# Linear attention sums taken over the normalised input instead of over values

## The chip, the cores and the metric

The kernel runs on one core of one Trainium2 chip. The metric is the time of one execution on the device in microseconds (us); lower is better. Everything is float32.

## What is computed

The reference is a two-layer network with adaptive layer norms. Only the start of its first layer is touched by the change: a linear attention with 16 heads of 16 columns over B = 2 batches of 2048 tokens of 256 columns. The modulation rows `sa`, `ca` come from a small matrix product.

```python
h = _layernorm(x, axis=-1) * (1 + ca) + sa
q = (h @ Wq.T + bq).reshape(B, N, H, HD)
k = (h @ Wk.T + bk).reshape(B, N, H, HD)
v = (h @ Wv.T + bv).reshape(B, N, H, HD)
q = jax.nn.relu(q)
k = jax.nn.relu(k)
kv = jnp.einsum('bnhd,bnhp->bhdp', k, v)
k_sum = k.sum(axis=1)
denom = jnp.einsum('bnhd,bhd->bnh', q, k_sum)
ctx = jnp.einsum('bnhd,bhdp->bnhp', q, kv)
out = (ctx / jnp.maximum(denom, EPS_DENOM)[..., None]).reshape(B, N, C)
```

After it come a layer norm with residual, a mixture of 8 experts with two chosen per token, a second layer with softmax attention, and a product-key memory.

## The kernel before, in words

The program is a chain of stages, each a block in which the engines run their own instruction streams, held together by semaphores; a stage begins when all engines have left the one before. In order: modulation, sums of the linear attention (`stage_linear_attention_sums`), its application with norms and router logits (`stage_linear_attention_apply`), routing, experts, combination with the second layer's projection, attention, memory.

The 4096 tokens are 32 tiles of 128, in NG = 8 groups of G = 4 tiles; groups 0 to 3 are batch 0, groups 4 to 7 batch 1. The input x stays on chip (`x_res`).

**The sums stage, per group g.** VectorE takes layer norm statistics (L253, L256), ScalarE the root (L322), VectorE the reciprocal (L261), the normalising itself in four operations (L264), then scale (L270) and shift (L277) into `a_h`, one buffer. TensorE transposes h (L350), ScalarE copies the result into `a_hT` (L326). TensorE forms the queries (L360), which ScalarE takes through bias and relu (L332), and SyncE stores h (L236) and q (L238) in device memory. For each tile, TensorE forms keys and values together, 512 columns (L378); VectorE adds the bias (L285) and takes the maximum with 0 of the key half (L287); TensorE then multiplies keys by values for the sums (L369): for each half c of 128 key columns once against the 128 values of the same half and once against a column of ones. After a group's last tile VectorE adds the sums out of PSUM to `kvsum` (L292).

The order is written out by hand. VectorE of group g does: statistics of g+1, tile 0, normalising of g+1, tile 1, scale, tile 2, shift, tile 3, the add into `kvsum`. TensorE does: keys and values of tile s, then sums of tile s-1; after the last tile's, the transposes of g+1, the last sums, the queries of g+1.

**The apply stage.** The heads' blocks of `kvsum` are cut out (`b_kvd`, L528). Per group SyncE loads q and h, the function `weights` there issues three loads of one expert's weights (`wg`, `wu`, `wd`, L484), and SyncE stores h2 (L477), for which it waits on VectorE. TensorE forms the context (L666, L668), VectorE divides by the denominators (L554 to L558), norms follow. The experts stage waits for all weights.

**The attention stage** of the second layer starts with memsets: GpSimd's of parts of `t_k` (L1537) and `t_v` (L1539), and VectorE's of `t_peak` (L1559), all ahead of the first maxima (L1574).

Of the kernel before, what the change touches and what calls it, by code (L numbers as in the profile page):

```python
# [15 lines left out]
F32 = mybir.dt.float32  # L16
# [84 lines left out]
def stage_modulation(k):  # L101
    nc, io = k.nc, k.io
    with ExitStack() as ctx:
# [16 lines left out]
        dve_steps, row_ready, row_out, bc_in = sem("m_dve"), sem("m_row"), sem("m_rowout"), sem("m_bc")  # L120
        with nc.Block() as block:
            @block.sync
            def _(sp):
# [3 lines left out]
                for l in range(2):  # L127
# [7 lines left out]
                             k.modrow_dram[0].rearrange("b m d -> (b m d)").partition_broadcast(P)).then_inc(bc_in, 16)  # L135
                sp.wait_ge(row_ready, 2)
                sp.dma_start(k.modrow_dram[1], row[:, 1, :, :]).then_inc(row_out, 16)
                sp.wait_ge(row_out, 32)
                sp.wait_ge(bc_in, 16)
# [45 lines left out]
def stage_linear_attention_sums(k):  # L185
    nc, io = k.nc, k.io
    with ExitStack() as ctx:
        def sb(name, shape, dt=F32):
            return ctx.enter_context(nc.sbuf_tensor(name, shape, dt))

        def psum(name, shape):
            return ctx.enter_context(nc.psum_tensor(name, shape, F32))

        def sem(name):
            return k.ctx.enter_context(nc.semaphore(name))

        KV = P + 1
        wq = sb("wq", [P, DC, D])
        wkv = sb("wkv", [P, DC, 2 * D])
        bq = sb("bq", [P, DC])  # L200
        bkv = sb("bkv", [P, 2 * D])
        stats = sb("a_stats", [P, G, 6])
        mv = sb("a_mv", [P, G, 2])
        std = sb("a_std", [P, G])
        xn = sb("a_xn", [P, G, D])
        h = sb("a_h", [P, G, D])
        hT = sb("a_hT", [P, DC, GT])
        qT = sb("a_qT", [P, DC, GT])
        kv = sb("a_kv", [P, 2, 2 * D + 1])
        hT_ps = psum("hT_ps", [P, DC, 512])  # L210
        q_ps = psum("q_ps", [P, DC, 512])
        kv_ps = psum("kv_ps", [P, 2, 512])
        sum_ps = psum("sum_ps", [P, DC, 512])

        w_in, const_ready = sem("a_w_in"), sem("a_const")
        dve_steps, stats_ready, std_ready, h_ready = sem("a_dve"), sem("a_stats"), sem("a_std"), sem("a_h")
        hT_done, hT_ready, q_done, q_ready = sem("a_hT"), sem("a_hTr"), sem("a_q"), sem("a_qr")
        kv_done, kv_added, kv_ready = sem("a_kvd"), sem("a_kva"), sem("a_kvr")
        sums_done, sums_read = sem("a_sd"), sem("a_sr")
        h_out, q_out = sem("a_ho"), sem("a_qo")  # L220
        W_IN = 16 * (3 + DC + 2)
        with nc.Block() as block:
            @block.sync
            def _(sp):
                sp.dma_start(wq[:], io["L0_WqT"].rearrange("(c p) n -> p c n", p=P)).then_inc(w_in, 16)
                sp.dma_start(wkv[:, :, 0:D], io["L0_WkT"].rearrange("(c p) n -> p c n", p=P)).then_inc(w_in, 16)
                sp.dma_start(wkv[:, :, D:2 * D], io["L0_WvT"].rearrange("(c p) n -> p c n", p=P)).then_inc(w_in, 16)
                for c in range(DC):
                    sp.dma_start(bq[:, c:c + 1], io["L0_attn_bq"][c * P:(c + 1) * P].rearrange("(p o) -> p o", o=1)).then_inc(w_in, 16)
                sp.dma_start(bkv[:, 0:D], io["L0_attn_bk"].partition_broadcast(P)).then_inc(w_in, 16)  # L230
                sp.dma_start(bkv[:, D:2 * D], io["L0_attn_bv"].partition_broadcast(P)).then_inc(w_in, 16)
                sp.nop().then_inc(h_out, 16)
                sp.nop().then_inc(q_out, 16)
                for g in range(0, NG):
                    sp.wait_ge(h_ready, g + 1)
                    sp.dma_start(k.h_dram[bass.ts(g, GT), :].rearrange("(s p) d -> p s d", p=P), h[:]).then_inc(h_out, 16)  # L236
                    wait_alone(sp, q_ready, DC * (g + 1))
                    sp.dma_start(k.qT_dram[:, :, bass.ts(g, GT)].rearrange("c p n -> p c n"), qT[:]).then_inc(q_out, 16)  # L238
                sp.wait_ge(h_out, 16 * (NG + 1))
                sp.wait_ge(q_out, 16 * (NG + 1))  # L240

            @block.vector
            def _(dve):
                o = Order(dve, dve_steps)
                nc.vector.memset(k.kvsum[:], 0.0).then_inc(const_ready, 1)
                nc.vector.memset(kv[:, :, 2 * D:], 1.0).then_inc(const_ready, 1)
                dve.wait_ge(const_ready, 2)
                LN_STEPS = G + 1 + G + 1

                def statistics(g):  # L250

                    for s in range(G):
                        o.mark(nc.vector.bn_stats(stats[:, s, :], k.x[:, bass.ds(g * G + s, 1), :]))  # L253
                    o.settle_alone()
                    for s in range(G):
                        nc.vector.bn_aggr(mv[:, s, :], stats[:, s, :]).then_inc(stats_ready, 1)  # L256

                def normalise(g):

                    dve.wait_ge(std_ready, g + 1)  # L260
# [159 lines left out]

def stage_linear_attention_apply(k):
# [1842 lines left out]
```

## Time and profile before

| | us |
|---|---|
| median of 3 runs | 2759.06 (2758.99 to 2766.68) |
| the profiled execution | 2755.65 |
| its span in the profile | 2753.9 |
| sums stage, from its first instruction to the next stage's first load | 31.8 to 166.5 |
| apply stage, to the routing's first load | 166.5 to 308.2 |

One execution was profiled; times in its rows count from the start of the span. Engines are TensorE (PE, with PEld for loads of the stationary operand), VectorE (DVE), ScalarE (ACT), GpSimd (POOL) and SyncE (SP, which issues most transfers).
### The profile page before, as it was taken

Reading aid. Unit: us, or ns where it says so; the run is one execution under the profiler, and the core shown is the slowest. Engines: PE = TensorE matmul, PEld = TensorE weight load, DVE = VectorE, ACT = ScalarE, POOL = GpSimd, SP = SyncE. Lnnn points to the kernel's source line nnn. Section 1 sums busy time; section 2 is a strip of 40 time slices with the busy share of each in tenths; the row PEclk is TensorE's granted clock in tenths of the full one; section 3 lists DMA queues with packets and bytes.
Section 4 is the critical chain, followed back from the end, with each engine's and each line's share of the span. In section 5 each row is a group of like instructions: output and inputs, shape, how many; then the busy total and the mean of one; then the engine's idle time right before and its main releaser. Section 6 shows DMA issues by size and latency. Waiting matters only on the chain. (4 is left out here: it accounts for less than half of the span.)

```text
span 2753.9 us, 35840 instructions
## 1 busy us (share of the span) xinstructions
PE 2344.6 (85%) x12378; PEld 1207.6 (44%) x12378; DVE 1943.2 (71%) x4510; ACT 1506.6 (55%) x1980; POOL 469.0 (17%) x468
## 2 busy tenths in 40 slices
PE   5968699999956646999999999999999999677886
PEld 2658566666633322333333333333333333245554
DVE  4647733333328857888888888888888887298996
ACT  1114211111112222888888888888888888555552
POOL 0013121111144210000000000000000000077775
PEclk8975579999979985999999999999999999899998
DMA  5136301111143344133233323323332330177776
GB/s 177 69 107 230 103 27 47 46 45 46 45 111 107 138 132 57 31 61 61 39 53 61 54 39 60 61 45 47 61 53 40 60 59 11 60 220 234 247 228 179
DMA packets 126140, 244.47 MB, mean 89 GB/s; under 512 B 28902, under 2 KB 69350, under 8 KB 119562
## 3 DMA queue, kind: packets, MB, share of 16 engines
q1 hardware_dynamic: 88682, 147.77, 23.4%
q0 software_dynamic: 27056, 85.09, 10.6%
q10 hardware_dynamic: 10224, 9.31, 1.0%
q8 instruction: 102, 1.67, 0.3%
q14 instruction: 76, 0.62, 0.1%
HBM read 187.67 MB, written 53.37 MB: 88 GB/s over the span
## 5 line engine op out<-in xcount | busy, mean ns | idle before, releaser
L1574 DVE TENSOR_REDUCE t_peak<-t_mx_ps 128x2 f32<-128x1024 f32 (+1 forms) x896 | 936.3, 1069 | 189.3 <-PE t_mx_ps L1671 178.5
L1634 ACT ACTIVATE t_p<-t_sT_ps 128x1024 f32<-128x1024 f32 x1024 | 991.6, 1022 | 127.2 <-PE t_sT_ps L1696 127.1
L1671 PE MATMUL t_mx_ps<-t_k,t_q 48*128 48x512 f32 x1792 | 504.0, 442 | 87.4 <-DVE t_peak L1574 87.4
L1707 PE MATMUL t_pv_ps<-t_p,t_v 128*32 128x512 f32 x4096 | 546.4, 605 | 0.7 <-ACT t_p L1634 0.6
L1696 PE MATMUL t_sT_ps<-t_q,t_k 50*128 50x512 f32 x2048 | 485.9, 440 | 13.3 <-DMA t_q<-t_negT 8.9
L1696 PEld LDWEIGHTS t_sT_ps<-t_q,t_k 50*128 50x128 f32 x2048 | 205.2, 185 | 350.3 <-ACT t_p L1634 281.3
L1671 PEld LDWEIGHTS t_mx_ps<-t_k,t_q 48*128 48x128 f32 x1792 | 221.0, 190 | 303.8 <-DVE t_peak L1574 233.9
L1871 POOL DMA_INDIRECT p_Y<-in_L_table_dram,p_sl x256 | 254.8, 995 | 224.8 <-DVE p_sl L1956 148.7
L1543 POOL COPY t_v<-v 128x256 f32<-128x256 f32 x32 | 12.7, 400 | 1211.5 <-PE t_pv_ps L1707 1211.5
L1038 DVE TENSOR_TENSOR e_fuse<-e_u_ps,e_silu 128x512 f32<-128x512 f32 x71 | 49.1, 691 | 204.2 <-PE e_u_ps L972 204.2
L1642 ACT ACTIVATE t_gain<-t_sT_ps 128x1024 f32<-128x1024 f32 x128 | 131.0, 1023 | 101.3 <-PE t_sT_ps L1671 101.3
L1570 DVE CUSTOM_DVE_ANT_0 t_sums<-t_mx_ps,t_gain 128x512 f32<-128x512 f32 x256 | 174.1, 680 | 0.0
L1707 PEld LDWEIGHTS t_pv_ps<-t_p,t_v 128*32 128x32 f32 x4096 | 80.8, 108 | 182.9 <-issue 181.3
L2136 PE MATMUL p_out_ps<-p_Y,p_diag 128*128 128x256 f32 x512 | 127.1, 405 | 31.9 <-ACT p_diag L2063 31.7
L1016 ACT COPY e_y<-e_y_ps 128x256 f32<-128x256 f32 x71 | 26.4, 372 | 202.4 <-PE e_y_ps L981 202.4
L972 PE MATMUL e_g_ps<-wg,e_xT 128*128 x284 | 136.1, 602 | 0.4 <-issue 0.3
L981 PE MATMUL e_y_ps<-wd,e_fuseT 128*128 x568 | 134.3, 379 | 0.9 <-DVE e_fuseT L1042 0.9
L972 PE MATMUL e_u_ps<-wu,e_xT 128*128 x284 | 134.3, 595 | 0.0
L2136 PEld LDWEIGHTS p_out_ps<-p_Y,p_diag 128*128 128x128 f32 x512 | 102.8, 204 | 65.6 <-ACT p_diag L2063 44.3
L941 POOL DMA_INDIRECT e_x<-h_dram,e_sl x73 | 68.8, 943 | 354.6 <-DVE e_sl L1046 351.7
L2126 PE MATMUL p_sim_ps<-wsim,p_hT 128*128 128x512 f32 x256 | 119.3, 611 | 11.4 <-ACT p_hT L2047 11.4
L981 PEld LDWEIGHTS e_y_ps<-wd,e_fuseT 128*128 128x128 f32 x568 | 107.9, 190 | 45.5 <-issue 34.6
(219 smaller groups left out, 2663.4 us busy)
## 6 DMA issues: line engine op xcount, KB each, us to landing
t_q<-qk_dram SPq DMA_DIRECT2D x192, 128.0 KB, 4.9
t_k<-qk_dram SPq DMA_DIRECT2D x192, 128.0 KB, 7.6
qk_dram<-c_parts SPq DMA_DIRECT2D x32, 512.0 KB, 3.7
ys_dram<-e_y ACTq DMA_DIRECT2D x71, 128.0 KB, 1.7
od_dram<-t_o SPq DMA_DIRECT2D x128, 64.0 KB
od<-od_dram SPq DMA_DIRECT2D x16, 512.0 KB, 5.8
t_kd<-kd_dram SPq DMA_DIRECT2D x192, 32.0 KB, 7.7
x_res<-in_L_attn_x_dram SPq DMA_DIRECT2D x1, 4096.0 KB, 21.1
```

Of the source, the lines that this page charges most:

```text
L972: mm = nc.tensor.matmul(ps[:], XT[:, w, c, :], weight[:, bass.ds(e, 1), c, :], start=(c == 0), stop=(c == DC - 1))
L981: mm = nc.tensor.matmul(y_ps[:, 0:D], fuseT[:, c, :], k.wd[:, bass.ds(e, 1), c, :], start=(c == 0), stop=(c == FC - 1))
L1570: nc.vector.tensor_tensor_reduce(sums[:], mx_ps[:, 2, :], gain[:, jm % 2, GAINING.index(tile), :], 1.0, LOWEST, ALU.add, ALU.max, peak[:, ...
L1574: nc.vector.reduce_max(peak[:, w, at:at + count], mx_ps[:, 0:2, :] if count == 2 else mx_ps[:, 2:3, :], AX.X).then_inc(mx_read, 1)
L1634: nc.scalar.activation(probs[:, kt % 2, hf * 1024:(hf + 1) * 1024].rearrange("p (j n) -> p j n", n=512), sT_ps[:, slot], ACT.Exp).then_inc ...
L1642: nc.scalar.activation(gain[:, jm % 2], sT_ps[:, slot], ACT.Relu).then_inc(e_done, 1)
L1671: return nc.tensor.matmul(to, q[half:half + ROWS, u, m * P:(m + 1) * P], keys[half:half + ROWS, u], start=True, stop=True)
L1696: mm = nc.tensor.matmul(sT_ps[:, slot, j, :], kk[half:half + ROWS + PARTS, u, kt * P:(kt + 1) * P], q[half:half + ROWS + PARTS, u, qb * 51 ...
L1707: mm = nc.tensor.matmul(pv_ps[j * VW:(j + 1) * VW, :], v[:, u, kt, :], probs[:, kt % 2, j * 512:(j + 1) * 512], start=(kt == 0), stop=(kt ...
L1871: nc.gpsimd.indirect_dma_start(Y[:, u, j, :], None, io["L1_table"], bass.IndirectOffsetOnAxis(ap=sl[:, u, j:j + 1], axis=0)).then_inc(y_in ...
L2126: mm = nc.tensor.matmul(sim_ps[:, u % 2, n * 512:(n + 1) * 512], hT[:, c, u * P:(u + 1) * P], k.wsim[:, c, n * 512:(n + 1) * 512], start=( ...
L2136: mm = nc.tensor.matmul(out_ps[:, 0:D], diag[:, v % 2, j, :], Y[:, v, j, D:], start=(j == 0), stop=(j == PH - 1))
```

## The change

1. Values are not formed for every token. Since v = h Wv + bv, the sum over tokens of relu(k) times v is (sum of relu(k) times h) Wv plus (sum of relu(k)) times bv. So TensorE forms keys only (256 columns, `project_keys`), and the sums are relu(k) against h with a column of ones behind it (257 columns), accumulated in PSUM over all 16 tiles of a batch. VectorE copies them out once per batch (`collect`); at the end TensorE transposes them, ScalarE copies the transposes, TensorE multiplies by Wv for the diagonal blocks only, and VectorE adds the bias term into `kvsum`.
2. ScalarE does the normalising, with a bias of -mean/deviation that VectorE prepares in `inverse`. `a_h` and `a_hT` have two buffers. Statistics are taken one group earlier, between tile 2 and tile 3. TensorE waits for the weights before its first transposes.
3. The experts' weights are loaded in the sums stage, three loads ahead of each group's store of h, and their buffers are reserved before that stage.
4. A semaphore of the modulation stage is merged with another. In the attention stage GpSimd instead of VectorE clears `t_peak`, and VectorE waits for it.

The core of the diff:

```diff
                 for g in range(NG):
+                    for n, t in (("L0_gate", k.wg), ("L0_up", k.wu), ("L0_down", k.wd)):
+                        sp.dma_start(t[:, g], io[n][g].rearrange("(c p) f -> p c f", p=P)).then_inc(k.w_moe_in, 16)
                     sp.wait_ge(h_ready, g + 1)
+                    if g >= 1:
+                        sp.wait_ge(h_out, 16 * g)
...
                 def tile(g, s):
+                    t = g * G + s
+                    dve.wait_ge(k_done, t + 1)
+                    if t >= 2:
+                        dve.wait_ge(sums_done, t - 1)
+                    nc.vector.tensor_tensor(keys[:, s % 2, :], k_ps[:, s % 2, 0:D], bk[:], ALU.add).then_inc(k_added, 1)
+                    dve.wait_ge(k_added, t + 1)
+                    nc.vector.tensor_scalar_max(keys[:, s % 2, :], keys[:, s % 2, :], 0.0).then_inc(k_ready, 1)
+
+                def collect(b):
+                    dve.wait_ge(sums_done, (b + 1) * GB * G)
+                    nc.vector.tensor_copy(kh[:, b], sum_ps[:, :, 0:HW]).then_inc(kh_ready, 1)
...
+                for g in range(NG):
+                    if g + 1 < NG:
+                        inverse(g + 1)
                     tile(g, 0)
+                    if g + 1 < NG:
+                        scale(g + 1)
+                    if g == GB:
+                        collect(0)
                     tile(g, 1)
+                    if g + 1 < NG:
+                        shift(g + 1)
                     tile(g, 2)
+                    if g + 2 < NG:
+                        statistics(g + 2)
                     tile(g, 3)
+                collect(1)
+                for b in range(B):
+                    dve.wait_ge(kh_ready, B)
+                    nc.vector.tensor_copy(k.kvsum[:, b, :, P:], kh[:, b, :, D:]).then_inc(const_ready, 1)
+                    dve.wait_ge(k_done, NT + b + 1)
+                    for c in range(DC):
+                        nc.vector.scalar_tensor_tensor(k.kvsum[:, b, c, 0:P], bv[:, c * P:(c + 1) * P], kh[:, b, c, D:],
+                                                       k_ps[:, b, c * P:(c + 1) * P], ALU.mult, ALU.add).then_inc(const_ready, 1)
...
+                def normalise(g):
+                    act.wait_ge(minus_ready, g + 1)
+                    if g >= 1:
+                        act.wait_ge(h_ready, g)
+                    for s in range(G):
+                        nc.scalar.activation(xn[:, s, :], k.x[:, g * G + s, :], ACT.Identity,
+                                             bias=minus[:, s:s + 1], scale=std[:, s:s + 1]).then_inc(xn_ready, 1)
...
                 def sums(g, s):
-                    pe.wait_ge(kv_ready, g * G + s + 1)
+                    t = g * G + s
+                    pe.wait_ge(k_ready, t + 1)
+                    if t == GB * G:
+                        pe.wait_ge(kh_ready, 1)
                     for c in range(DC):
-                        for lo, hi, col in ((0, P, D + c * P), (P, KV, 2 * D)):
-                            mm = nc.tensor.matmul(sum_ps[:, c, lo:hi], kv[:, s % 2, c * P:(c + 1) * P],
-                                                  kv[:, s % 2, col:col + hi - lo], start=(s == 0 and lo == 0),
-                                                  stop=(s == G - 1), skip_group_check=True)
+                        mm = nc.tensor.matmul(sum_ps[:, c, 0:HW], keys[:, s % 2, c * P:(c + 1) * P], h[:, g % 2, s, :],
+                                              start=(t % (GB * G) == 0), stop=(t % (GB * G) == GB * G - 1))
                     mm.then_inc(sums_done, 1)
...
+                pe.wait_ge(w_in, W_IN)
+                transposes(0)
+                queries(0)
+                for g in range(NG):
                     for s in range(G):
+                        project_keys(g, s)
+                        if s == G - 1 and g + 1 < NG:
+                            transposes(g + 1)
                         if s >= 1:
                             sums(g, s - 1)
                     sums(g, G - 1)
+                    if g + 1 < NG:
                         queries(g + 1)
+                for b in range(B):
+                    pe.wait_ge(kh_ready, b + 1)
+                    for d in range(DC):
+                        for c in range(DC):
+                            mm = nc.tensor.transpose(hT_ps[:, b, d * D + c * P:d * D + (c + 1) * P], kh[:, b, c, d * P:(d + 1) * P], k.ident[:])
+                    mm.then_inc(hT_done, 1)
+                for b in range(B):
+                    pe.wait_ge(hT_ready, NG + b + 1)
+                    for c in range(DC):
+                        for d in range(DC):
+                            mm = nc.tensor.matmul(k_ps[:, b, c * P:(c + 1) * P], khT[:, b, d, c * P:(c + 1) * P], wv[:, d, c * P:(c + 1) * P],
+                                                  start=(c == 0 and d == 0), stop=(d == DC - 1), skip_group_check=True)
+                    mm.then_inc(k_done, 1)
...
                 load(0)
-                weights(0)
                 load(1)
                 for g in range(2, NG):
                     load(g)
-                    weights(g - 1)
                     store(g - 2)
-                weights(NG - 1)
...
+                nc.gpsimd.memset(peak[:], LOWEST).then_inc(ones_ready, 1)
+                pool.wait_ge(ones_ready, 2 * SLOTS + 1)
+                nc.gpsimd.memset(v[:, :, :, DH:], 1.0).then_inc(ones_ready, 1)
...
-                nc.vector.memset(peak[:], LOWEST).then_inc(peak_set, 1)
-                dve.wait_ge(peak_set, 1)
+                dve.wait_ge(ones_ready, 2 * SLOTS + 1)
```

## Rows read from the trace of the kernel before

**Rows 1.** Stretches: bounds, length, busy us of each engine, granted clock, transfers.
```profile
core 0: us, PE busy (x) PEld busy (x) DVE busy (x) ACT busy (x) POOL busy (x), PEclk, DMA share, GB/s
63.50:154.50 91.00, 89.11 (x385) 54.20 (x384) 56.45 (x136) 15.14 (x23) 0.00 (x0) 1.00 0.19 70
166.10:179.00 12.90, 0.01 (x1) 0.02 (x1) 2.70 (x11) 0.00 (x0) 2.33 (x1) 0.54 0.47 112
209.00:308.00 99.00, 78.54 (x352) 74.58 (x352) 73.21 (x185) 38.24 (x73) 25.65 (x11) 0.50 0.59 193
...
860.00:880.00 20.00, 12.15 (x47) 7.24 (x48) 18.10 (x40) 5.99 (x13) 8.09 (x8) 1.00 0.40 139
```

**Rows 2.** Timeline, TensorE, groups 0 and 1: start, duration, instruction [idle before it].
```profile
60.00 3.70 PE L360 MATMUL q_ps<-a_hT,wq 128*128 128x512 f32 x8 [0.31 <-ACT a_hT L326]
...
63.53 3.60 PE L378 MATMUL kv_ps<-wkv,a_hT 128*128 128x512 f32 x8
...
66.97 0.95 PE L369 MATMUL sum_ps<-a_kv 128*128 128x128 f32 x8
...
69.58 0.95 PE L369 MATMUL sum_ps<-a_kv 128*128 128x128 f32 x8
...
73.00 1.07 PE L350 MATMUL hT_ps<-ident,a_h 128*128 128x128 f32 x8
...
73.90 0.95 PE L369 MATMUL sum_ps<-a_kv 128*128 128x128 f32 x8
```

**Rows 3.** Timeline, VectorE and ScalarE, the same group.
```profile
60.18 1.41 DVE L253 BATCH_NORM_STATS2 a_stats<-x_res 128x6 f32<-128x256 f32 x4
...
61.62 0.38 DVE L256 BATCH_NORM_AGGREGATE a_mv<-a_stats 128x2 f32<-128x6 f32 x4
...
68.61 0.30 DVE L287 TENSOR_SCALAR a_kv<-a_kv 128x256 f32<-128x256 f32 x1
...
68.82 1.22 DVE L270 TENSOR_TENSOR a_xn<-a_xn,mods 128x1024 f32<-128x1024 f32 x1
...
69.95 0.69 DVE L285 TENSOR_TENSOR a_kv<-kv_ps,bkv 128x512 f32<-128x512 f32 x1
...
70.67 0.29 DVE L287 TENSOR_SCALAR a_kv<-a_kv 128x256 f32<-128x256 f32 x1
...
74.10 1.01 ACT L326 COPY a_hT<-hT_ps 128x1024 f32<-128x1024 f32 x1 [9.10 <-PE hT_ps L350]
74.89 0.43 DVE L292 TENSOR_TENSOR kvsum<-sum_ps,kvsum 128x258 f32<-128x258 f32 x1 [1.48 <-PE sum_ps L369]
```

**Rows 4.** Timeline, TensorE, experts stage: 128x256 matmuls and what follows.
```profile
550.86 1.89 PE L981 MATMUL e_y_ps<-wd,e_fuseT 128*128 x8
...
552.58 0.38 PE L964 MATMUL e_xT_ps<-ident,e_x 128*128 128x128 f32 x2
```

**Rows 5.** Timeline, start and end of the sums stage.
```profile
34.94 1.38 DVE L264 TENSOR_SCALAR a_xn<-x_res,a_mv,a_std 128x256 f32<-128x256 f32 x4
...
48.36 3.60 PE L378 MATMUL kv_ps<-wkv,a_hT 128*128 128x512 f32 x8
...
154.57 3.60 PE L378 MATMUL kv_ps<-wkv,a_hT 128*128 128x512 f32 x8
...
165.60 0.43 DVE L292 TENSOR_TENSOR kvsum<-sum_ps,kvsum 128x258 f32<-128x258 f32 x1 [1.15 <-PE sum_ps L369]
```

**Rows 6.** Timeline, ScalarE's normalising of four tiles in the apply stage.
```profile
193.13 2.07 ACT L630 ACTIVATE b_xn<-b_y,b_shift,b_std 128x256 f32<-128x256 f32 x4 [0.44 <-DVE b_shift L547]
```

**Rows 7.** Waits in the apply stage: us in total, times, longest.
```profile
DVE b_rden L554 <- PE ctx_ps L668: 10.1, 1, 10.1
...
SPq L477 <- DVE b_h L590: 49.7, 8, 11.0
```

**Rows 8.** Transfers from 180 to 280 us: issues, size, us to landing.
```profile
wd<-in_L_down_dram SPq DMA_DIRECT2D x7, 512.0 KB, 6.7
```

**Rows 9.** Attention stage, instructions by tile: duration least, median, most; first and last start.
```profile
L1574 DVE TENSOR_REDUCE t_peak<-t_mx_ps x896: 678/1224/1226, 1036.7 to 2324.1; 128x2 f32<-128x1024 f32 x129, 128x1 f32<-128x512 f32 x51
...
L1539 POOL MEMSET t_v<- x1: 742/742/742, 1031.1 to 1031.1; 128x768 f32 x1
```

More of the change, by code:

```diff
@@ L119, in stage_modulation @@
         silu_done, mod_done = sem("m_silu"), sem("m_mod")
-        dve_steps, row_ready, row_out, bc_in = sem("m_dve"), sem("m_row"), sem("m_rowout"), sem("m_bc")
+        dve_steps, row_ready, row_out = sem("m_dve"), sem("m_row"), sem("m_rowout")
         with nc.Block() as block:
@@ L134, in _ @@
                 sp.dma_start(k.mods[:].rearrange("p b m d -> p (b m d)"),
-                             k.modrow_dram[0].rearrange("b m d -> (b m d)").partition_broadcast(P)).then_inc(bc_in, 16)
+                             k.modrow_dram[0].rearrange("b m d -> (b m d)").partition_broadcast(P)).then_inc(row_out, 16)
                 sp.wait_ge(row_ready, 2)
                 sp.dma_start(k.modrow_dram[1], row[:, 1, :, :]).then_inc(row_out, 16)
-                sp.wait_ge(row_out, 32)
-                sp.wait_ge(bc_in, 16)
+                sp.wait_ge(row_out, 48)
                 sp.wait_ge(x_in, 16)
@@ L477, in store @@
                     sp.dma_start(k.h2_dram[bass.ts(g, GT), :].rearrange("(s p) d -> p s d", p=P), h2[:]).then_inc(h2_out, 16)
-                def weights(e):
-                    if not isinstance(e, int):
-                        sp.wait_ge(k.w_moe_in, 48 * e)
-                    for n, t in (("L0_gate", k.wg), ("L0_up", k.wu), ("L0_down", k.wd)):
-                        sp.dma_start(t[:, bass.ds(e, 1)].rearrange("p e c f -> p (e c) f"),
-                                     io[n][bass.ds(e, 1)].rearrange("e (c p) f -> p (e c) f", p=P)).then_inc(k.w_moe_in, 16)
                 load(0)
-                weights(0)
                 load(1)
@@ L1442, in stage_attention @@
         qk_in = [sem(f"t_in{u}") for u in range(SLOTS)]
-        ones_ready, v_ones, v_ready, wo_in, wo_ready = sem("t_ones"), sem("t_vones"), sem("t_vr"), sem("t_woi"), sem("t_wor")
-        mx_done, mx_read, peak_set, neg_ready = sem("t_mxd"), sem("t_mxr"), sem("t_pks"), sem("t_nr")
+        ones_ready, v_ready, wo_in, wo_ready = sem("t_ones"), sem("t_vr"), sem("t_woi"), sem("t_wor")
+        mx_done, mx_read, neg_ready = sem("t_mxd"), sem("t_mxr"), sem("t_nr")
         nT_done, high_ready, nT_ready, row_in = sem("t_nTd"), sem("t_nTh"), sem("t_nTr"), sem("t_row")
@@ L1538, in _ @@
                 pool.wait_ge(ones_ready, 2 * SLOTS)
-                nc.gpsimd.memset(v[:, :, :, DH:], 1.0).then_inc(v_ones, 1)
+                nc.gpsimd.memset(peak[:], LOWEST).then_inc(ones_ready, 1)
+                pool.wait_ge(ones_ready, 2 * SLOTS + 1)
+                nc.gpsimd.memset(v[:, :, :, DH:], 1.0).then_inc(ones_ready, 1)
                 def copy_v(n, u):
@@ L1728, in _ @@
                         maximum(c, u, jm, r)
-                pe.wait_ge(v_ones, 1)
+                pe.wait_ge(ones_ready, 2 * SLOTS + 2)
                 pe.wait_ge(row_in, ROW_LOADS)
@@ L2187, in build @@
             stage_modulation(k)
-            stage_linear_attention_sums(k)
             k.wg = sb("wg", [P, E, DC, F])
@@ L2191, in build @@
             k.wd = sb("wd", [P, E, FC, D])
+            stage_linear_attention_sums(k)
             stage_linear_attention_apply(k)
```

333 lines of the change are left out of this document (153 added, 180 removed).

## The prediction

> **What bounds the kernel now.** I looked first at busy time by stretch [rows 1]. In the linear attention sums, 63.5 to 154.5 us, TensorE is busy 89.1 of 91 us at granted clock 1.00 while VectorE is busy 56.5 and ScalarE 15: the stage runs at TensorE's pace. From 166.1 to 179 it hardly works, and in the apply stage after it the clock stands at 0.50. So an edit of the sums stage is worth what it takes from TensorE's queue there, until another engine's chain becomes longer.
>
> The timeline of one group then prices TensorE's work [rows 2]. Queries take 3.53 us from their first matmul to the first of keys and values. A float32 matmul is two records; at 512 columns the eight records of the queries step by 0.427 us, so they are 3.42 us, and 0.11 is the fill after a wait. From one tile's sums to the next tile's is 2.61 us; the four kv records in it are 4 x 0.427 = 1.71, which leaves 0.90 for the eight sum records (two matmuls of 128 columns and two of one column). The eight transposes take 0.90. Sum of a group: 3.42 + 4 x 2.61 + 0.90 = 14.76, and about 0.4 of waiting and refilling at the queries. It matches the whole: keys and values of group 0 start at 48.36, those of group 7 at 154.57 [rows 5], so the seven periods are 106.2 us, 15.17 each.
>
> **TensorE's edit.** Keys alone are 256 columns instead of 512, and the sums are two matmuls of 257 columns instead of four. The nearest row is the experts' down projection, 128x256 float32 with 128x128 weights: its eight records, each with its own weights, start at 550.86 and the next instruction at 552.58, 0.215 each [rows 4]. So keys cost 4 records, 0.86 a tile (was 1.71), and sums 0.86 (was 0.90). A group becomes 3.42 + 4 x 0.86 + 4 x 0.86 + 0.90 = 11.2 us. Were TensorE still never waiting, the gain would be 4.0 a group.
>
> **VectorE's edit.** It gives the four normalising operations (1.38 us together [rows 5]) to ScalarE and loses the add into kvsum of each group (0.43 [rows 3]). Its bias add is half as wide: 256 columns out of PSUM, for which the 258-column row has 0.43 against 0.69 at 512 [rows 3]. The pitch from add to maximum is 0.72 at 512, so 0.44 to 0.46 now, and from the maximum to the next operation 0.21: a tile is 0.65. The scale holds it 1.13, the shift as much; four statistics 1.44, and aggregating them about 0.3 of its 0.38 before the next can start [rows 3]. All eight tiles and steps of a group together are 4 x 0.65 + 2 x 1.13 + 1.44 + 0.3, 6.6 us, well under 11.2, but their order matters, for the maximum of tile 3 stands behind everything.
>
> **The chain inside a group**, from its first key matmul. Tile 0 is done at 0.86; its last record still runs 0.17 beyond its pitch, so VectorE starts near 1.07. Its maximum ends at 1.80, the sums may start at 1.96, TensorE is free at 1.71: a wait of 0.25. VectorE goes on: tile 0, scale, tile 1, shift, tile 2, statistics of the group after next, tile 3, which is 1.07 + 3 x 0.65 + 2 x 1.13 + 1.44 + 0.3 + 0.44 + 0.29 = 7.75. TensorE, without a wait, reaches the sums of tile 3 at 0.86 + 0.86 (keys 0, 1), 1.96 to 2.82 (sums 0), 3.68 (keys 2), 4.54 (sums 1), 5.4 (keys 3), 6.3 (transposes, whose shift was ready near 4.65), 7.2 (sums 2). So it waits there some 0.7, starts at 7.9, ends at 8.8 and finishes the queries at 12.2. The copy of hT on ScalarE, 1.01 us [rows 3], fits between transposes and queries, as before. Period: **12.2 us for 15.17**, so 3.0 of the 4.0 are gained; the statistics in front of tile 3 keep the rest. ScalarE has four normalising operations of 2.07 [rows 6], the hT copy, two query activations and a root in 12.2 us; the normalising starts during the previous queries, more than 3 us before the scale needs it. Were that cover gone, its 2.07 would come on top of the group.
>
> **Where groups differ.** In group 4 VectorE copies the first batch's sums out (514 columns of PSUM, 0.69 as at 512 [rows 3]) ahead of tile 1, and TensorE's first sums of batch 1 wait for it; then keys 2 are late for VectorE too: 1.0 us once. Group 6 has no statistics to come: 11.5. Seven periods: 5 x 12.2 + 13.2 + 11.5 = 85.7, against 106.2: 20.5 gained. Group 7 was 11.0 us to the kvsum add [rows 5]; now keys and sums with nothing between, held by VectorE only at the ends, 7.5: 3.5 gained.
>
> **What is added.** At the front, normalising on ScalarE takes 2.07 plus a hand-over of 0.44 [rows 6] for VectorE's 1.38, less a clearing of kvsum that falls away (516 columns, about 0.5): a loss of 0.6 before the first transposes. TensorE now waits for all weights ahead of those transposes, but they were issued seven microseconds earlier and I take them as landed (bound: 1 us of loss). At the back is a chain that no other work covers: copy of batch 1's sums 0.7, four transposes 0.6 with their hand-over, ScalarE's copy of 512 columns 0.6 (half of 1.01 plus the fixed part), four matmuls of 128 columns, 0.95 like eight records of the old sums [rows 2], two operations of 128 columns 0.5, and some 0.2 at each hand-over: 4.0 for the 0.43 of before, a loss of 3.6. Batch 0's half goes under it.
>
> **What is moved.** The 24 experts' weight loads leave SyncE's queue in the apply stage. There they lie ahead of the store of h2, for which SyncE waits 49.7 us in total on VectorE anyway [rows 7], so their issue costs nothing. VectorE waited for the context matmuls once, 10.1 us at the first group [rows 7]: loads of q and h are not what sets that stage. I give it zero, with a bound of 3 us of gain for less crowded loads, whose last of three lands in 6.7 us [rows 8]. In the sums stage three loads now stand before each group's store of h. They are about 1.5 us of issue and 1.5 MB in 12.2 us; the buffer of h is double, and the q store has a group's time to land before ScalarE waits for it. Cost zero; uncovered, a store late by 5 us would stall ScalarE's queries, then TensorE's next ones. In the attention stage the clearing of the peaks goes from VectorE to GpSimd, before its memset at 1031.1, which lasts 0.74; VectorE's first reduction runs at 1036.7 [rows 9]: hidden by 5 us. The shared semaphores change nothing that I can find.
>
> **The sum.** 20.5 + 3.5 - 0.6 - 3.6 = 19.8 us. The profiled execution took 2755.65 (span 2753.9), so about 2735.8 of that kind; the median of the runs lies 3.4 above it, so I say **2739 us**, 0.7% less.
>
> **Rivals.** *The saving is given back to VectorE's chain* (7%). If each hand-over or VectorE operation is longer than counted, the period is nearer 14.2 than 12.2; that needs 2 us more per group, more than the statistics and a tile together. For it: the chain is now what binds, and ScalarE's normalising is a new link. Against it: all rows but the hand-overs are the kernel's own. Time 2751 to 2759.
>
> *TensorE's clock falls in the sums stage* (5%), the case on the other side. The stage is now 8% idle in gaps of 0.25 and 0.7 us. At granted 0.50 a group's TensorE work is 22.4 us, 7.2 above today's period; all eight groups so would give 2759 + 58 = 2817, and two groups of ten microseconds extra eat the whole gain. For it: the apply stage sits at 0.50 with TensorE busy 79% [rows 1]. Against it: from 860 to 880 us, with TensorE busy only 61%, the granted clock is 1.00 [rows 1], so I count on 1.00. The Trainium skill, "TensorE: Matmul & The Clock Gate", section "A second HAM failure mode: psum-queue depth-cycling", speaks against the change here: frequent small idles between groups of matmuls can make the clock go back and forth. By that rule the stage would come out between 2739 and 2817; the stretch at 860 us does not agree with it.
>
> *More than counted* (8%). If the statistics do not delay tile 3, or the apply stage loses its crowding, TensorE's 11.4 a group or 3 us there give 2731 to 2735.
>
> **How the numbers follow.** Forecast 80%, 2735 to 2746 by itself (hand-overs 0.2 each way over eight groups, the tail within 1.5, the median within 3). The range 2730 to 2750 takes in the third rival and the near end of the first. About 0.3%, 8 us, is what a measurement of this kernel tells from no change, so faster means under 2751: 88%. The first rival gives 7% of no change, the second 5% of slower.
>
> **What would show it.** In the profile after: key matmuls of group 0 near 49 and of group 7 near 134.5; a period of 12.2 with a wait of 0.7 us of TensorE on VectorE's maximum of tile 3 and 0.25 at tile 0; the granted clock 1.00; the last addition into kvsum near 146; the apply stage as long as before. Wrong it would be if sum matmuls step by more than 0.22, if ScalarE's normalising ends after tile 0, or if stores wait behind the weights.

## The result, and the profile after

| | before | after |
|---|---|---|
| median, us | 2759.02 (2758.39 to 2766.68, 4 runs) | 2736.52 (2734.02 to 2739.83, 4 runs) |
| span of the profiled execution | 2753.9 | 2735.0 |
| first key matmul to the next stage's first load | 118.2 | 98.0 |
| from there to the first context matmul | 12.5 | 11.5 |
| from there to the end | 2574.9 | 2577.4 |

The ratio is 0.9919 (95% interval 0.9901 to 0.9936): 22.5 us less, where 19.8 had been forecast. The last three lines are read off the timelines of one execution each.

By stretch, the kernel after against [rows 1] (columns: the stretch, its length, busy time of TensorE, its weight loads, VectorE, ScalarE, GpSimd, then granted clock, share of the DMA engines, GB/s). The line runs from group 0's first key matmul to group 7's:

```profile
48.07:134.07 86.00, 82.09 (x338) 57.43 (x337) 46.93 (x131) 29.57 (x51) 0.00 (x0) 1.00 0.68 214
```

TensorE is busy 82.1 of 86 us, still the engine that sets the pace, and its clock stays at 1.00. Seven periods take 86.0 us where they took 106.2 [rows 5].

The timeline of one group, against [rows 2] and [rows 3] (start, duration, engine, what; xN folds N records into one; in brackets the idle time before and what ended it; ScalarE, the weight loads, the transfers and some of VectorE's rows are left out):

```profile
60.30 1.89 PE L410 MATMUL k_ps<-wk,a_hT 128*128 128x256 f32 x8
61.36 0.42 DVE L301 TENSOR_TENSOR a_keys<-k_ps,bk 128x256 f32<-128x256 f32 x1 [5.10 <-PE k_ps L410]
62.03 1.22 DVE L285 TENSOR_TENSOR a_xn<-a_xn,mods 128x1024 f32<-128x1024 f32 x1
62.17 1.13 PE L420 MATMUL sum_ps<-a_h,a_keys 128*128 128x257 f32 x4
63.14 1.03 PE L410 MATMUL k_ps<-wk,a_hT 128*128 128x256 f32 x4
64.01 1.09 PE L420 MATMUL sum_ps<-a_h,a_keys 128*128 128x257 f32 x4
64.94 1.03 PE L410 MATMUL k_ps<-wk,a_hT 128*128 128x256 f32 x4
65.62 1.40 DVE L271 BATCH_NORM_STATS2 a_stats<-x_res 128x6 f32<-128x256 f32 x4
65.80 1.04 PE L392 MATMUL hT_ps<-ident,a_h 128*128 128x128 f32 x8
66.67 1.03 PE L420 MATMUL sum_ps<-a_h,a_keys 128*128 128x257 f32 x4
67.35 0.39 DVE L301 TENSOR_TENSOR a_keys<-k_ps,bk 128x256 f32<-128x256 f32 x1
67.78 0.29 DVE L303 TENSOR_SCALAR a_keys<-a_keys 128x256 f32<-128x256 f32 x1
68.13 1.13 PE L420 MATMUL sum_ps<-a_h,a_keys 128*128 128x257 f32 x4 [0.42 <-DVE a_keys L303]
69.10 3.60 PE L401 MATMUL q_ps<-a_hT,wq 128*128 128x512 f32 x8
...
134.07 1.89 PE L410 MATMUL k_ps<-wk,a_hT 128*128 128x256 f32 x8
141.68 0.69 DVE L307 COPY a_kh<-sum_ps 128x514 f32<-128x514 f32 x1 [1.23 <-PE sum_ps L420]
142.43 0.66 PE L443 MATMUL hT_ps<-ident,a_kh 128*128 128x128 f32 x4 [0.35 <-DVE a_kh L307]
142.93 2.00 PE L449 MATMUL k_ps<-wv,a_khT 128*128 128x128 f32 x16
144.96 0.61 DVE L339 SCALAR_TENSOR_TENSOR kvsum<-bv,a_kh,k_ps 128x128 f32<-128x128 f32 x2 [0.25 <-PE k_ps L449]
```

Read it from the end of the group backwards. The sums of tile 3 (68.13) wait for VectorE's maximum (67.78), which stands behind the add (67.35), which waits for nothing of TensorE (the keys of tile 3 were there at about 66) but for the aggregates and the four statistics in front of it (65.62). Queries start at 56.87, 69.10, 81.33 and 93.56, a period of 12.23. After the last group, every step of the tail is ended by the step before it on another engine: copy out of PSUM, transposes, four products, the bias term, done at 145.57.

TensorE's waits in the seven periods (engine and line waited for, us in total, times, longest):

```profile
PE sum_ps L420 <- DVE a_keys L303: 2.1, 5, 0.4
PE sum_ps L420 <- DVE a_kh L307: 1.8, 1, 1.8
```

Five waits of 0.4 at tile 3, and the one in group 4 for the copy of batch 0's sums. Group 4's period is 13.29, 1.06 longer than the others'.

The apply stage's waits in the kernel after, for [rows 7]; then one row of the kernel before, its first product with the mask; and the attention stage's clearing and first reduction, for [rows 9] (for the latter: least, median and longest duration in ns, then first and last start):

```profile
PE ctx_ps L683 <- DMA b_qT<-qT_dram: 19.9, 3, 12.7
DVE b_rden L571 <- PE ctx_ps L685: 9.7, 1, 9.7
DVE b_kvd L545 <- DMA b_beta<-in_L_attn_beta_dram: 6.7, 1, 6.7
```

```profile
173.25 0.29 DVE L528 TENSOR_TENSOR b_kvd<-kvsum,b_mask 128x128 f32<-128x128 f32 x1 [7.22 <-DMA b_beta<-in_L_attn_beta_dram]
```

```profile
L1592 DVE TENSOR_REDUCE t_peak<-t_mx_ps x896: 680/1225/1227, 1013.4 to 2300.0; 128x2 f32<-128x1024 f32 x129, 128x1 f32<-128x512 f32 x51
...
L1557 POOL MEMSET t_peak<- x1: 262/262/262, 1007.3 to 1007.3; 128x192 f32 x1
```

The prediction did not look at the third wait: the apply stage's first VectorE operation stands 6.7 us until the last of six constant loads lands, and in the kernel before it stood 7.2. The moved clearing ends 5.8 us before the first reduction starts.

### The profile page after: what moved, and what is told of

It reads as the page before. It is cut to its first block and busy times, and to the rows that moved or that the text cites. A ratio compares the mean times of both kernels' runs of the same rounds, so it can differ in the third digit from the quotient of the medians.

```text
span 2735.0 us, 35665 instructions
## 1 busy us (share of the span) xinstructions
PE 2322.4 (85%) x12274; PEld 1205.1 (44%) x12274; DVE 1923.6 (70%) x4484; ACT 1524.0 (56%) x2014; POOL 472.5 (17%) x469
## 5 line engine op out<-in xcount | busy, mean ns | idle before, releaser
L1563 POOL COPY t_v<-v 128x256 f32<-128x256 f32 x32 | 12.7, 399 | 1211.4 <-PE t_pv_ps L1725 1211.4
```

## The experiments

A median holds the scatter of the whole program, so each kernel was also read by its own stages: key stage (first key matmul to the apply stage's first load), apply front (from there to the first context matmul), and the later stages.

### before_again, before_third, after_again

Where do 22.5 us come from when the changed stages show about 21? The kernels themselves, unchanged, once more.

> The kernel before, profiled once more, for its stages behind the apply stage: in its first profile the last stage took 379.5 us, while in ten profiles of changed kernels it took 382 to 386. Theory (scatter of single executions; that first profile was 3.4 us under the median of its kernel): near 383 here too. Rival (the change made the last stage 4 us longer): again near 379.5. The sums stage should take 118.1 us from its first key matmul to the next stage's first load, as before.

> The same again: theory, a last stage of 380 to 386 us and a stretch of 6 to 7.3 us between the apply stage's first load and its first masked product; rival, 379.5 us.

> The changed kernel itself, as the base for the runs beside it. Every theory: about 22 us under the kernel before, ratio near 0.992; key matmuls of group 0 at 48.1 us, period of a group 12.2 us, sums stage over at about 146 us. What it tells apart: if the stages behind the apply stage last as long as in the kernel before within a us or two, then what the medians show beyond the 20 us of the sums stage is scatter; if they are again shorter by the same amounts, the change does something to them.

Measured: before_again 2762.93 and before_third 2760.97, one execution each, with one of 2760.78 beside them; after_again 2737.82 against 2758.42, ratio 0.9923 (0.9910 to 0.9937). By stages, us:

| | key stage | apply front | combination | attention | memory, end |
|---|---|---|---|---|---|
| before | 118.2 | 12.5 | 244.1 | 1338.5 | 379.5 |
| before_again | 118.2 | 12.9 | 243.3 | 1343.4 | 384.9 |
| before_third | 118.2 | 12.7 | 243.4 | 1343.1 | 382.9 |
| after | 98.0 | 11.5 | 243.0 | 1337.6 | 384.8 |
| after_again | 98.0 | 11.5 | 241.8 | 1340.0 | 384.3 |

The key stage is 118.16 in all three profiles before and 98.01 in both after, so 20.15 of the gain is sure, and the apply front gives 1.0 to 1.4 more. The last stage first looked 5 us longer after the change; that the change had lengthened it falls, because two more profiles of the kernel before have it at 384.9 and 382.9. The profiled kernel before had caught a short one. Attention and combination scatter by several us too. The first ratio's interval, 0.9901 to 0.9936, is 17.7 to 27.3 us: the medians' 22.5 and 20.6 and the 21.3 of these two stages can't be told apart, and what lies between them was not traced to a cause.

### stats_last: statistics behind tile 3

```diff
-                    if g + 2 < NG:
-                        statistics(g + 2)
                     tile(g, 3)
+                    if g + 2 < NG:
+                        statistics(g + 2)
```

> The changed kernel with the statistics of the group after next moved behind tile 3. Theory (the statistics in front of tile 3 hold TensorE back by 0.4 to 0.7 us in each of six groups): period 11.5 us as in group 6, which has no statistics to come; 4.1 us less than the changed kernel, 26 to 27 us under the kernel before; VectorE is just as busy. Rival (VectorE's amount of work sets the pace, not its order): no change, period 12.2. Second rival (the statistics are now too late for ScalarE's normalising): the wait moves to the scale, period 12.2 or more.

Measured: key stage 94.6, 3.4 less (4.1 expected). Its group, with the two sums and the statistics now side by side:

```profile
66.20 1.40 DVE L271 BATCH_NORM_STATS2 a_stats<-x_res 128x6 f32<-128x256 f32 x4
66.20 1.90 PE L420 MATMUL sum_ps<-a_h,a_keys 128*128 128x257 f32 x8
67.94 3.60 PE L401 MATMUL q_ps<-a_hT,wq 128*128 128x512 f32 x8
...
79.49 3.60 PE L401 MATMUL q_ps<-a_hT,wq 128*128 128x512 f32 x8
```

The sums of tiles 2 and 3 are now eight records without a gap, and the period is 11.55, TensorE's own work with 0.15 of waiting at tile 0: what group 6 has in the kernel after, where no statistics are left to take. So 0.68 us in each of five groups is the statistics' place. The expectation counted six groups; group 4 stays at 13.28, because there TensorE waits for the copy out of PSUM and not at tile 3. The median, 2736.88 (ratio 0.9920, 0.9907 to 0.9933), is only 0.9 below after_again's. That interval is 7 us wide, and in the profiled executions a longer combination stage, 245.5 against 241.8, hides the gain. Three us can't be read from a median of five here; from the stage they can.

### stats_twice and stats_four: the same operation repeated

Statistics in front of tile 3 are taken once more, or three times more, into a buffer nobody reads.

```diff
                     if g + 2 < NG:
+                        for r in range(1):   # 3 in stats_four
+                            for t in range(G):
+                                o.mark(nc.vector.bn_stats(spare[:, r, t, :], k.x[:, (g + 2) * G + t, :]))
                         statistics(g + 2)
                     tile(g, 3)
```

> The changed kernel with the four statistics operations done once more into an unused buffer, in front of the statistics of six groups. Theory (VectorE's chain up to tile 3 is the pace of the stage): all of the added 1.43 us shows in each of six periods, 13.65 us for 12.2, 8.6 us more in all, 14 us under the kernel before. Rival (there is room, because VectorE is busy only 60%): under 2 us more. Clock rival: TensorE now idles 1.8 us in a stretch per group; if that made the granted clock fall, the periods would be near 20 us.

> The same with three additional passes. Chain theory: 4.3 us more in each of six periods, 16.5 us, 26 us more than the changed kernel and 3 to 4 us over the kernel before, with the granted clock at 1.00. Clock rival: with one idle stretch of about 4.7 us in each group the granted clock falls below 1.00 in the stage, and the matmuls behind each idle stretch take up to twice as long: up to 7 us more per group on top, 2790 us or more in the worst case.

Measured: stats_twice 2746.6, ratio 0.9956 (0.9941 to 0.9970); key stage 105.8, 7.8 more (8.6 expected). stats_four 2774.22, ratio 1.0057 (1.0043 to 1.0072); key stage 133.7, 35.7 more (26 expected of the chain alone). First the wait at tile 3 and the stretch from 60 to 120 us in stats_twice, then in stats_four:

```profile
71.15 1.13 PE L424 MATMUL sum_ps<-a_h,a_keys 128*128 128x257 f32 x4 [1.72 <-DVE a_keys L304]
...
60.00:120.00 60.00, 51.98 (x210) 35.79 (x209) 34.73 (x100) 19.87 (x34) 0.00 (x0) 1.00 0.55 178
```

```profile
96.22 2.08 PE L424 MATMUL sum_ps<-a_h,a_keys 128*128 128x257 f32 x4 [4.34 <-DVE a_keys L304]
98.09 5.61 PE L405 MATMUL q_ps<-a_hT,wq 128*128 128x512 f32 x8
...
60.00:120.00 60.00, 46.28 (x153) 30.13 (x154) 32.98 (x101) 16.31 (x29) 0.00 (x0) 0.86 0.42 132
```

One more set of statistics grows the wait from 0.42 to 1.72 and the period from 12.23 to 13.53, one for one: in front of tile 3 VectorE's time is TensorE's time. The set costs 1.30, less than the 1.40 that its row lasts, since the next operation starts before its end. Three more sets are not three times that in all. The wait grew by 3.92 to 4.34, and six times 3.92 is 23.5 us; the stage grew by 35.7. With idle times of 4.34 the clock fell: the mean granted clock of the stretch is 0.86, the four records of sums behind each long wait took 1.63 to 2.08 us instead of 1.13, and the queries after them 4.21 to 5.61 from first start to last end instead of 3.60. So some 12 us are the clock. This is the rival on the other side of my prediction, and it is real; in these runs it came with gaps far wider than those that the change leaves. The Trainium skill, "TensorE: Matmul & The Clock Gate", section "HAM oscillation — how this bites in real kernels", describes bursts of matmuls that start slow after each long wait, over and over; the rows of stats_four agree with it. Its section "A second HAM failure mode: psum-queue depth-cycling", on frequent small idles that make the clock go back and forth, had been weighed against the change in the prediction; no run here shows that at idles of 0.4 to 1.8 us a group, where the clock stood at 1.00.

### norm_idle and norm_tile0: normalising back on VectorE, at two places

The same four operations, 1.38 us, with ScalarE's taken out: in norm_idle ahead of tile 0, in norm_tile0 behind it.

```diff
                     if g + 1 < NG:
                         inverse(g + 1)
+                        normalise(g + 1)   # norm_idle
                     tile(g, 0)
                     if g + 1 < NG:
+                        normalise(g + 1)   # norm_tile0
                         scale(g + 1)
```

> The changed kernel with the normalising back on VectorE, placed behind tile 3, while TensorE does the queries. Theory (only what stands between tile 0 and tile 3 on VectorE counts): the period stays 12.2 us, and the start is 0.5 to 1.0 us shorter, for one hand-over is gone: 0 to 1 us less than the changed kernel. Rival (the gain of the change comes in part from taking 1.38 us per group from VectorE): 9 us more.

> The same normalising on VectorE, but between tile 0 and the scale, where the kernel before has it. Chain theory: 1.38 us more in each of six groups and near 1 in the seventh, less the shorter start: 8 to 9 us more than the changed kernel, period 13.6. Rival (VectorE's amount of work counts): the same time as with it behind tile 3.

Measured: norm_idle 2739.36, ratio 0.9928 (0.9912 to 0.9944), period 12.23 and key stage 98.0, exactly as without it. norm_tile0 2752.71, ratio 0.9972 (0.9959 to 0.9984), period 13.70, key stage 110.0 (8 to 9 more expected, 12.0 more measured). In norm_idle the operations lie beside the queries, then the transposes of group 0:

```profile
39.15 1.97 PE L387 MATMUL hT_ps<-ident,a_h 128*128 128x128 f32 x8 [18.05 <-DMA bv<-in_L_attn_bv_dram]
67.99 1.38 DVE L283 TENSOR_SCALAR a_xn<-x_res,a_mv,a_std 128x256 f32<-128x256 f32 x4
68.76 3.60 PE L396 MATMUL q_ps<-a_hT,wq 128*128 128x512 f32 x8
```

In norm_tile0, the sums of tile 1 and of tile 3 of an ordinary group, group 4's wait for the copy out of PSUM, and the stretches around it:

```profile
68.53 1.14 PE L415 MATMUL sum_ps<-a_h,a_keys 128*128 128x257 f32 x4 [1.22 <-DVE a_keys L307]
72.69 1.13 PE L415 MATMUL sum_ps<-a_h,a_keys 128*128 128x257 f32 x4 [0.42 <-DVE a_keys L307]
109.69 1.28 PE L415 MATMUL sum_ps<-a_h,a_keys 128*128 128x257 f32 x4 [3.29 <-DVE a_kh L311]
...
108.00:112.00 4.00, 2.31 (x7) 1.95 (x8) 3.30 (x5) 0.00 (x0) 0.00 (x0) 0.81 0.99 309
112.00:116.00 4.00, 4.00 (x19) 3.39 (x18) 3.05 (x12) 0.01 (x1) 0.00 (x0) 0.76 0.69 244
```

Equal work on VectorE costs nothing during the queries and 1.47 us a group behind tile 0. There the sums of tile 1 wait for it, 1.22 us, while the wait at tile 3 stays at 0.42. So it isn't the amount of work on VectorE that decides, but whether it stands between TensorE's keys and the maximum that the sums wait for. ScalarE's taking over the normalising is worth nothing by itself at norm_idle's place. In group 4 a wait of 3.29 us (1.81 in the kernel after) was followed by a clock of 0.76. That group took 16.44, where 13.28 and 1.47 make 14.75: 1.7 of the unexpected 3 us are there, the clock again. The rest is small sums: 1.47 for 1.38 in each group, and 1.5 in the seventh where 1 had been said. At the start, h of group 0 is ready 0.8 us earlier in norm_idle, but its transposes wait for the weights until 39.15, so nothing is gained.

### wide_keys: 512 columns again

Keys and values are formed together as before, with the value half unread; all else stays as after the change.

```diff
-                            mm = nc.tensor.matmul(k_ps[:, s % 2, 0:D], hT[:, g % 2, c, s * P:(s + 1) * P], wk[:, c, :],
+                            mm = nc.tensor.matmul(k_ps[:, s % 2, :], hT[:, g % 2, c, s * P:(s + 1) * P], wkv[:, c, :],
```

> The changed kernel with keys and values formed for every token again, 512 columns per matmul; the value half is not read, all else is as changed. Theory (the columns taken from TensorE are the gain): TensorE is the pace again, 3.42 + 4 x 1.71 + 4 x 0.86 + 0.90 = 14.6 us a group, seven periods 102 to 103 for 86, group 7 3.4 us longer: 20 us more than the changed kernel, within 3 us of the kernel before. Rival (the order, the double buffers and ScalarE's share gave a good part): 10 us more or less.

Measured: 2760.87, ratio 1.0000 (0.9987 to 1.0012); period 14.64 (14.6 expected), key stage 118.9, 20.9 more than after. Its group and its stretch:

```profile
75.14 3.60 PE L401 MATMUL q_ps<-a_hT,wq 128*128 128x512 f32 x8
78.57 3.60 PE L410 MATMUL k_ps<-wkv,a_hT 128*128 128x512 f32 x8
89.78 3.60 PE L401 MATMUL q_ps<-a_hT,wq 128*128 128x512 f32 x8
...
63.50:150.00 86.50, 85.54 (x284) 49.35 (x283) 41.08 (x111) 25.01 (x43) 0.00 (x0) 1.00 0.55 182
```

TensorE is busy 85.5 of 86.5 us, and with this one edit undone the kernel takes the time of the kernel before; its key stage of 118.9 is even 0.7 above. The gain is the half of the key and value columns that TensorE no longer forms; the other edits of the stage (period 14.64 for 15.17) do not quite pay for the copy in group 4 and the tail.

### weights_back: the experts' loads in the apply stage again

```diff
 # sums stage
                 for g in range(NG):
-                    for n, t in (("L0_gate", k.wg), ("L0_up", k.wu), ("L0_down", k.wd)):
-                        sp.dma_start(t[:, g], io[n][g].rearrange("(c p) f -> p c f", p=P)).then_inc(k.w_moe_in, 16)
...
 # apply stage
                 load(0)
+                weights(0)
                 load(1)
                 for g in range(2, NG):
                     load(g)
+                    weights(g - 1)
                     store(g - 2)
+                weights(NG - 1)
                 store(NG - 2)
```

> The changed kernel with the experts' weights loaded in the apply stage again, in the places of the kernel before. Theory (the move is worth next to nothing): sums stage unchanged, apply stage 0.5 to 1 us longer, because the first load of q lands later beside them: 0 to 1.5 us more than the changed kernel. Rival (the move is worth 2 to 3 us, which would be the part of the gain that the sums stage does not show): 2 to 3 us more. Second rival (the loads in the sums stage hold up its stores): less time than the changed kernel.

Measured: 2739.14, ratio 0.9929 (0.9914 to 0.9945); key stage 98.0, so three loads ahead of each store of h cost the sums stage nothing. From first context to last logits 128.8 in both: in the body of the apply stage the loads don't matter either. The apply front is 13.1 against 11.5. Its first product with the mask:

```profile
152.80 0.29 DVE L550 TENSOR_TENSOR b_kvd<-kvsum,b_mask 128x128 f32<-128x128 f32 x1 [7.84 <-DMA b_beta<-in_L_attn_beta_dram]
```

What differs is the time from the first constant load to the first masked product: 7.3 here and 6.7 to 7.3 in the three profiles of the kernel before, 6.0 to 6.4 in all eight profiles of kernels that have the experts' loads in the sums stage and the constants' in the apply stage. The front as a whole is 12.5 to 13.1 in those four profiles and 11.5 to 12.3 in these eight; the means differ by 1.1 us, and that is what the move is worth, there alone. Why the six constants land later when the large loads are still to come stays open.

### early_loads: the constants a stage earlier

The apply stage's six constant loads (mask, router, gamma and beta twice) are issued at the end of the sums stage, into buffers reserved ahead of it.

```diff
+                sp.dma_start(k.mask[:], io["head_mask"]).then_inc(k.b_w_in, 16)
+                sp.dma_start(k.router[:], io["L0_router"].rearrange("(c p) n -> p c n", p=P)).then_inc(k.b_w_in, 16)
+                for b in range(B):
+                    sp.dma_start(k.gamma[:, b, :], io["L0_attn_gamma"].partition_broadcast(P)).then_inc(k.b_w_in, 16)
+                    sp.dma_start(k.beta[:, b, :], io["L0_attn_beta"].partition_broadcast(P)).then_inc(k.b_w_in, 16)
                 sp.wait_ge(h_out, 16 * NG)
                 sp.wait_ge(q_out, 16 * NG)
...
```

> The changed kernel with the apply stage's six constant loads (mask, router, gamma and beta twice) issued at the end of the sums stage, behind its last store. The apply stage now starts with 6.1 us from the first of these loads to the first product with the mask, in which no engine computes. Theory (the loads' issue and landing is what that stretch is made of, and nothing else waits behind it): the stretch shrinks to under 1 us, 5.5 us less than the changed kernel. Rival (the loads then delay the end of the sums stage by as much): no change.

Measured: 2730.41, ratio 0.9905 (0.9890 to 0.9920). The first masked product, at 152.25 before this edit behind 6.7 us of waiting:

```profile
147.75 0.29 DVE L542 TENSOR_TENSOR b_kvd<-kvsum,b_mask 128x128 f32<-128x128 f32 x1 [0.54 <-PEq L242]
```

From the first key matmul to it are 98.0 us against 104.0: 6.0 gained, 5.5 expected. The kernel before had that stretch too, from its first load to its first product: 6.7 to 7.3 us in its three profiles. The median lies 26.6 us under that of the kernel before beside it (2757.05); for the kernel after these were 22.5 and 20.6.

### best: what the experiments point to

Statistics behind tile 3, normalising on VectorE ahead of tile 0, early constants, and in the apply stage TensorE signals its buffers free ahead of its own waits, so SyncE can load q and h at once.

```diff
+                pe.nop().then_inc(ctx_done, 1)
+                pe.nop().then_inc(h_used, 1)
+                pe.nop().then_inc(hT_done, 1)
+                pe.nop().then_inc(lg_read, 1)
                 pe.wait_ge(w_in, 16 * (2 + 2 * B))
                 pe.wait_ge(kvd_ready, B * DC * 2)
-                pe.nop().then_inc(ctx_done, 1)
-                pe.nop().then_inc(h_used, 1)
-                pe.nop().then_inc(hT_done, 1)
-                pe.nop().then_inc(lg_read, 1)
```

> All that the experiments point to: statistics behind tile 3, normalising on VectorE behind them, the early constant loads, and the first loads of q and h let go at the start of the apply stage instead of behind the masked products. By the stages measured so far: 3.5 us from the statistics, 0.4 to 1.0 from the shorter start, 5.5 from the loads, 1.5 from q, together 11 to 12 us less than the changed kernel, 32 us under the kernel before, near 2726. Rival (statistics and normalising together no longer fit beside the queries): the scale waits, and 2 to 3 us of it are lost.

Measured: 2729.43, ratio 0.9893 (0.9877 to 0.9909), the fastest of all: 27.6 us under the kernel before beside it, where the kernel after had 22.5 and 20.6. Its front of the apply stage:

```profile
142.96 0.29 DVE L537 TENSOR_TENSOR b_kvd<-kvsum,b_mask 128x128 f32<-128x128 f32 x1 [0.54 <-PEq L242]
143.08 0.39 SPq L491 DMA_DIRECT2D b_qT<-qT_dram  x1
```

The first q load starts with the masked products and not after them. Period 11.55; the first context matmul is at 147.4, 10.8 earlier than in after_again (11 to 12 expected). The median shows 5 to 7 of these (32 under the kernel before expected). Why not all is not shown; the attention stage of its profile, 1344.0, is 4.0 longer than after_again's, so later stages scatter by about what is missing. Its median and early_loads' can't be told apart.

## Why the prediction held, and where its terms were off

**TensorE binds the stage, and the keys' columns are the gain: shown.** wide_keys undoes that term alone and the whole gain is gone.

**The step of a 256-column record, 0.215 us: as said.** Eight key records take 1.89 with the last one's tail, and four sum records of 257 columns 0.87 from start to start (62.17 to 63.14 holds 0.10 of hand-over). Reading the step from the nearest row, the experts' down projection [rows 4], and not from mean durations (379 ns) made this term right.

**Period 12.2: measured 12.23,** with the statistics ahead of tile 3 as what holds it: shown by stats_last (11.55 without) and stats_twice (13.53 with two). The idle time there is 0.42 in the trace, 0.6 from start to start, for 0.7; at tile 0 TensorE waits 0.15 for 0.25. Both were counted long, 0.2 together. Left out were the 0.06 to 0.10 that four records of sums take beyond 0.87 from start to start at tiles 0, 1 and 3, 0.26 a group. So that the period came out within 0.03 is in part luck: two small errors cancel.

**Groups that differ.** Group 4 costs 1.06 more (1.0), group 6 takes 11.55 (11.5), group 7 to its end 7.6 (7.5). Seven periods are 86.0 (85.7). Gained: 20.2 and 3.4, for 20.5 and 3.5.

**The tail.** 3.9 us for 4.0, so 3.5 lost for 3.6. Read as a whole the key stage gives 20.15 for 20.4.

**The start: the step that was wrong, though small.** I took the weights as landed before the first transposes. They were not. The kernel after, and the same two rows of TensorE in the kernel before:

```profile
37.49 1.22 DVE L294 TENSOR_TENSOR a_h<-a_xn,mods 128x1024 f32<-128x1024 f32 x1
39.22 1.97 PE L392 MATMUL hT_ps<-ident,a_h 128*128 128x128 f32 x8 [17.90 <-DMA bv<-in_L_attn_bv_dram]
42.29 5.94 PE L401 MATMUL q_ps<-a_hT,wq 128*128 128x512 f32 x8 [1.10 <-ACT a_hT L359]
...
38.89 1.97 PE L350 MATMUL hT_ps<-ident,a_h 128*128 128x128 f32 x8 [16.99 <-DVE a_h L277]
42.05 6.48 PE L360 MATMUL q_ps<-a_hT,wq 128*128 128x512 f32 x8 [1.19 <-ACT a_hT L326]
```

h is ready at 38.7, the transposes start at 39.22, 0.5 late, inside the bound of 1 us. Counted from each stage's first load, h is ready 0.3 later than before, so the normalising with its hand-over cost 0.3 for 0.6, and the weights 0.5 for nothing: the transposes start 7.06 or 7.07 after that load in the three profiles before, 7.85 and 7.89 in the two after, 0.8 lost for 0.6. The first key matmul does not show it as well, because the first queries run while TensorE's clock rises and take 5.46 to 6.48 us in three profiles of the kernel before. It comes 16.5, 15.5 and 15.7 us behind the first load before the change, 16.7 and 17.1 after it.

**The moved loads.** Nothing in the sums stage and nothing in the body of the apply stage, as said (weights_back). The front of the apply stage, where I put zero with a bound of 3, gave about 1.1. In the sums stage (issues from 48 to 134 us; count, KB each, median us to landing)

```profile
wd<-in_L_down_dram SPq DMA_DIRECT2D x7, 512.0 KB, 7.0
h_dram<-a_h SPq DMA_DIRECT2D x7, 512.0 KB, 6.8
```

the stores of h behind the weights take 6.8 us to land, and nobody waits for them.

**The clearing of the peaks: hidden,** by 5.8 us for 5 said.

**The rivals.** VectorE's chain did not give the saving back, but the runs show how near it is: 1.3 us more in front of tile 3 of each of six groups cost 7.8 us in all. The clock stayed at 1.00 with TensorE 95% busy in the stage and idle 0.4 at a time (once 1.8); in stats_four and in one group of norm_tile0 it fell, behind idle times of 4.34 and 3.29 us. The third rival, more than counted, happened in part: 1.1 us at the apply front.

**The size.** 20.15 and 1.1, less 0.8 at the start, are 20.5 us from the stages, for 19.8: 0.2 less in the key stage, 0.2 more lost at the start, and 1.1 at the apply front that had been put at zero. The medians show 22.5 and 20.6. The 2 us between 20.5 and 22.5 are within the interval of the ratio; no run gives them a cause.

## What to carry to other kernels

Where one engine sets a stage's pace, price the edit by the step of the nearest row of like shape, then walk the other engine's queue in order: how much it has to do matters little beside what stands in front of the one result that the pacing engine waits for. An edit of a few us is read in its stage, from a first to a last instruction, since a whole program's time scatters by as much. And look at the first wait of each stage: constants that could have been loaded a stage earlier were worth 6 us here, reordering the statistics 3.4.

## What the runs showed of the hardware that was not expected

With TensorE's waits inside the groups at 1.72 us, once in 13.5, the granted clock stayed at 1.00 (stats_twice). At 4.34 us it averaged 0.86 over 60 us (stats_four), and one single wait of 3.29 us was followed by 0.76 in the next four (norm_tile0, group 4). In these two runs TensorE was charged twice: for the wait, and for the work behind it.

The six constants of the apply stage landed some 1 us later when the experts' weights had not been loaded in the stage before, though no load of weights was in flight then in either kernel. What carries over from the one stage to the other was not found.
